# Sums divided, residual added and rows normalised inside the experts' block, in three parts

## The diff under test

The block of `divide_and_add` is gone. In `experts` VectorE takes the reciprocal of the weight sums, then per tile one fused multiply-and-add and one statistics instruction. Tiles 0 to 3 are done before the first pair; 4 to 21 between the additions of the first pair; 22 to 48 between those of the second. Each part has its own variance, root (on ScalarE) and reciprocal. The load of `xtab` is in three pieces, the second behind the weights of expert 1 and the third behind those of expert 4. Weights are issued expert by expert, and TensorE awaits each expert's in the first pair. Tile 49 is dropped; the last pair has one tile. The second pair and the last but one are unrolled on VectorE and ScalarE.

```diff
-        X = acc[:, :, 0:C]
-        experts(nc, sb, pb, sem, gated, ident, X, out, Wr, br, fW1, fb1, fg1, fbe1, fm1, fv1,
+        experts(nc, sb, pb, sem, gated, ident, acc, xtab, out, Wr, br, fW1, fb1, fg1, fbe1, fm1, fv1,
...
-def divide_and_add(nc, sb, sem, acc, small, xtab):
-
-    ctx = ExitStack()
-    with ctx:
-        parts = 5
-        K = NT // parts
-        xm = [sb(f"d_x{n}", [P, K, C], F32, at=ctx) for n in range(parts)]
-        s_x = [sem(f"d_x_loaded{n}") for n in range(parts)]
-        s_dve = sem("d_dve_b")
-        with nc.Block() as block:
-            @block.sync
-            def _(sp):
-                for n in range(parts):
-                    sp.dma_start(xm[n][:, :, :], xtab[n * K * P:(n + 1) * K * P, :].rearrange(
-                        "(k p) c -> p k c", p=P)).then_inc(s_x[n], 16)
-
-            @block.vector
-            def _(dve):
-                ch = Count(dve, s_dve)
-                ch.link(dve.tensor_scalar(small[:, :, 0:1], acc[:, :, C:C + 1], 1.0e-30, None, ALU.max))
-                ch.link(dve.reciprocal(small[:, :, 0:1], small[:, :, 0:1]))
-                for n in range(parts):
-                    part = acc[:, n * K:(n + 1) * K, 0:C]
-                    ch.link(dve.tensor_tensor(part, part, bcast(small[:, n * K:(n + 1) * K, 0], C), ALU.mult))
-                    dve.wait_ge(s_x[n], 16)
-                    ch.link(dve.tensor_tensor(part, part, xm[n][:, :, :], ALU.add))
-
-
...
-        divide_and_add(nc, sb, sem, acc, small, xtab)
...
+PARTS = ((0, 4), (4, 22), (22, NT - 1))
...
+        X = acc[:, :, 0:C]
+        den, xm = t("f_den", [P, NT]), t("f_xm", [P, NT - 1, C])
...
+        s_x = [sem(f"f_x_loaded{n}") for n in range(len(PARTS))]
+        s_we = [sem(f"f_weights_loaded{e}") for e in range(NX)]
...
+                def stream(n):
+                    a, b = PARTS[n]
+                    sp.dma_start(xm[:, a:b, :], xtab[a * P:b * P, :].rearrange("(k p) c -> p k c", p=P)).then_inc(s_x[n], 16)
+
+                def weights(e):
+                    for to, w in ((w1, fW1), (w2, fW2), (wo, fWo)):
+                        sp.dma_start(to[:, e, :, :], w[e].rearrange("(a p) n -> p a n", p=P)).then_inc(s_we[e], 16)
+
+                stream(0)
...
-                for to, w in ((w1, fW1), (w2, fW2), (wo, fWo)):
-                    for e in range(NX):
-                        sp.dma_start(to[:, e, :, :], w[e].rearrange("(a p) n -> p a n", p=P)).then_inc(s_ld, 16)
+                for e in range(NX):
+                    weights(e)
+                    if e in (1, 4):
+                        stream(1 + e // 4)
...
-                tile_statistics(dve, X, st, 0, NT, s_st)
-                dve.wait_ge(s_st, NT)
-                mean_and_variance(dve, ch, st, mean[:, :], rs[:, :])
-                dve.sem_inc(s_var, 1)
-                dve.wait_ge(s_vroot, 1)
-                ch.link(dve.reciprocal(rs[:, :], var[:, :]))
+                ch.link(dve.tensor_scalar(den[:, :], acc[:, :, C], 1.0e-30, None, ALU.max))
+                ch.link(dve.reciprocal(den[:, :], den[:, :]))
+
+                def streamed(tiles):
+                    for k in tiles:
+                        n = [k in range(*part) for part in PARTS].index(True)
+                        dve.wait_ge(s_x[n], 16)
+                        dve.scalar_tensor_tensor(out=X[:, k, :], in0=X[:, k, :], scalar=den[:, k:k + 1], in1=xm[:, k, :],
+                                                 op0=ALU.mult, op1=ALU.add).then_inc(s_den, 1)
+                        dve.wait_ge(s_den, k + 1)
+                        dve.bn_stats(st[:, k, :], X[:, k, :]).then_inc(s_st, 1)
+
+                def spread_of(n):
+                    cut = slice(*PARTS[n])
+                    dve.wait_ge(s_st, PARTS[n][1])
+                    mean_and_variance(dve, ch, st[:, cut, :], mean[:, cut], rs[:, cut])
+                    dve.sem_inc(s_var, 1)
+
+                def scales(n):
+                    cut = slice(*PARTS[n])
+                    dve.wait_ge(s_vroot, n + 1)
+                    ch.link(dve.reciprocal(rs[:, cut], var[:, cut]))
+
+                streamed(range(*PARTS[0]))
+                spread_of(0)
+                scales(0)
...
-                dve.wait_ge(s_ld, 27 * 16)
-
...
+                def normalised(i, tiles=2):
 
                     gated(dve, "dve", s_xt, i + 1)
-                    for u in range(2):
+                    for u in range(tiles):
...
+                def pair(i, part=0, first=False, tiles=2, ahead=2):
 
                     if not first:
                         add_output(i + (-1), NX - 2)
...
+                        add_output(i, e, tiles)
                         if e == 1:
-                            both = X[:, bass.ds(i * 2, 2), :]
+                            both = X[:, bass.ds(i * 2, tiles), :]
                             dve.wait_ge(s_b, i + 1)
-                            ch.link(dve.tensor_tensor(both, both, pT[:, :, :], ALU.add))
+                            ch.link(dve.tensor_tensor(both, both, pT[:, 0:tiles, :], ALU.add))
                             dve.sem_inc(s_br, 1)
-                        if e == 2 and not last:
-                            normalised(i + 1)
+                        if e == 2 and ahead:
+                            normalised(i + 1, ahead)
+                        if part:
+                            a, b = PARTS[part]
+                            streamed(range(a + (b - a) * e // 6, a + (b - a) * (e + 1) // 6))
+                    if part:
+                        spread_of(part)
 
                 dve.sem_inc(s_xt, 1)
                 normalised(0)
-                pair(0, first=True)
-                with dve.Fori(1, PAIRS - 1) as i:
-                    ch.enter(i + (-1), 2 + 6 + 1 + 2 * NX)
+                pair(0, part=1, first=True)
+                scales(1)
+                pair(1, part=2)
+                scales(2)
+                with dve.Fori(2, PAIRS - 2) as i:
+                    ch.enter(i + (-2), 2 + 6 + 1 + 2 * NX)
                     pair(i)
-                ch.leave(PAIRS - 2)
-                pair(PAIRS - 1, last=True)
-                add_output(PAIRS - 1, NX - 2)
-                add_output(PAIRS - 1, NX - 1)
+                ch.leave(PAIRS - 4)
+                pair(PAIRS - 2, ahead=1)
+                pair(PAIRS - 1, tiles=1, ahead=0)
+                add_output(PAIRS - 1, NX - 2, 1)
+                add_output(PAIRS - 1, NX - 1, 1)
                 dve.sem_inc(s_done, 1)
 
...
-                act.wait_ge(s_var, 1)
-                act.activation(var[:, :], rs[:, :], ACT.Sqrt).then_inc(s_vroot, 1)
+                def roots(n):
+                    cut = slice(*PARTS[n])
+                    act.wait_ge(s_var, n + 1)
+                    act.activation(var[:, cut], rs[:, cut], ACT.Sqrt).then_inc(s_vroot, 1)
+
+                roots(0)
...
                 pair(0, first=True)
-                with act.Fori(1, PAIRS - 1) as i:
+                roots(1)
+                pair(1)
+                roots(2)
+                with act.Fori(2, PAIRS - 2) as i:
                     pair(i)
-                pair(PAIRS - 1, last=True)
-                relu(PAIRS - 1, NX - 1, pH2, h2, 1, s_h2, s_y, s_a2)
+                pair(PAIRS - 2, ahead=1)
+                pair(PAIRS - 1, tiles=1, ahead=0)
+                relu(PAIRS - 1, NX - 1, pH2, h2, 1, s_h2, s_y, s_a2, 1)
...
-                pe.wait_ge(s_ld, 27 * 16)
...
+                def layer(i, e, w, h_of, p, waits, done, tiles):
                     for s, v in waits:
                         gated(pe, "pe", s, v)
                     for m in range(2):
                         for c in range(2):
-                            mm = pe.matmul(p[e % 2][:, m, :], w[:, e, c, m * P:m * P + P], h_of(c), start=c == 0, stop=c == 1)
+                            mm = pe.matmul(p[e % 2][:, m, 0:tiles * P], w[:, e, c, m * P:m * P + P], h_of(c), start=c == 0, stop=c == 1)
                     mm.then_inc(done, 1)
...
+                def output(i, e, tiles=2):
                     gated(pe, "pe", s_a2, i * NX + (e + 3))
                     gated(pe, "pe", s_yr, i * NX + (e + 1))
-                    for u in range(2):
+                    for u in range(tiles):
                         for c in range(2):
                             mm = pe.matmul(pY[e % 2][:, u, :], h2[:, e % 2, c, u * P:u * P + P], wo[:, e, c, :],
                                            start=c == 0, stop=c == 1)
...
+                def pair(i, first=False, tiles=2, ahead=2):
                     for e in range(NX):
+                        if first:
+                            pe.wait_ge(s_we[e], 3 * 16)
                         if e == 0:
                             gated(pe, "pe", s_xt, i + 2)
-                        first_layer(i, e)
+                        first_layer(i, e, tiles)
                         if e == 0:
-                            for u in range(2):
+                            if first:
```

(101 more changed lines are left out.)

## What the kernel has to compute

```python
xn = _layernorm(x)
x = x + gnn(xn, src, dst, ...) + mix(xn, ...)     # gnn ends in a softmax-weighted sum over each node's edges
x = x + ffn(_layernorm(x), ...)

def ffn(x, Wr, br, W1, b1, g1, be1, m1, v1, W2, b2, g2, be2, m2, v2, Wo, bo):
    feat = jnp.mean(x, axis=0)                    # over a leading axis of length 1
    w = softmax(feat @ Wr + br)                   # one weight per node and expert
    h = relu(bn(einsum('bfd,edh->bfeh', x, W1) + b1, ...))
    h = relu(bn(einsum('bfeh,ehk->bfek', h, W2) + b2, ...))
    y = einsum('bfeh,ehd->bfed', h, Wo) + bo
    return einsum('bfed,fe->bfd', y, w)
```

## Where the time went without the edit

| | |
|---|---|
| time, median of 3 runs | 6261.07 us (6257.98 to 6265.99) |
| profiled execution, its own time | 6261.69 us |
| its span in the profile | 6260.0 us |
| PE busy over the span | 5067.6 us (81%) |
| DVE busy | 3659.9 us (58%) |
| ACT busy | 2773.9 us (44%) |
| POOL busy | 3297.1 us (53%) |

### Its profile

How to read it: one execution, slowest core, us unless ns; L and a number is a source line. 1 busy time by engine, 2 the same in 40 slices (tenths; PEclk the granted TensorE clock), 3 DMA queues, 4 the chain that set the end, 5 groups by cost and what they waited for, 6 DMA issues and landing times. The chain is left out here.

```text
span 6260.0 us, 140135 instructions
## 1 busy us (share of the span) xinstructions
PE 5067.6 (81%) x33230; PEld 3614.6 (58%) x33230; DVE 3659.9 (58%) x7385; ACT 2773.9 (44%) x6841; POOL 3297.1 (53%) x3539
## 2 busy tenths in 40 slices
PE   5794777887877788769588888888888859999999
PEld 3693443444433444348466666656666638888888
DVE  5787777767677666658665556666565552222222
ACT  4001455555555555420355555555555523333333
POOL 5401777777777777620477777777777720000000
PEclk9896999999999999989799999999999969999999
DMA  6551333333333333348233333333333340000000
GB/s 214 142 181 60 110 110 110 110 109 111 111 110 111 111 110 109 98 106 280 80 115 114 114 114 114 115 114 114 114 115 114 114 118 6 6 5 7 5 7 6
DMA packets 292027, 627.86 MB, mean 100 GB/s; under 512 B 80837, under 2 KB 159427, under 8 KB 291848
## 3 DMA queue, kind: packets, MB, share of 16 engines
q0 software_dynamic: 160832, 428.90, 23.9%
q1 hardware_dynamic: 116820, 195.26, 9.5%
q10 hardware_dynamic: 14328, 3.14, 0.7%
HBM read 582.16 MB, written 44.88 MB: 100 GB/s over the span
## 5 line engine op out<-in xcount | busy, mean ns | idle before, releaser
L891 POOL DMA_INDIRECT g_row<-ztab,g_idx x1616 | 1544.1, 955 | 488.1 <-issue 432.5
L891 POOL DMA_INDIRECT w_row<-ztab,w_idx x1616 | 1532.5, 948 | 486.5 <-issue 427.1
L1351 PE MATMUL w_ps<-w_scaled,w_onehot 128*128 128x257 f32 x3232 | 1123.5, 439 | 355.7 <-ACT w_scaled L1283 244.1
L979 ACT ACTIVATE g_scaled<-g_row,ex 128x128 f32<-128x128 f32 x3232 | 1081.0, 393 | 643.1 <-DMA g_row<-ztab,g_idx 607.5
L1025 PE MATMUL g_ps<-g_scaled,g_onehot 128*128 128x258 f32 x3232 | 1017.6, 427 | 224.5 <-ACT g_scaled L979 103.0
L1283 ACT ACTIVATE w_scaled<-w_row,ex 128x256 f32<-128x256 f32 x1616 | 812.2, 508 | 870.1 <-DMA w_row<-ztab,w_idx 865.5
L1427 DVE TENSOR_TENSOR acc<-acc,w_ps 128x257 f32 x1616 | 681.5, 422 | 763.7 <-PE w_ps L1351 682.3
L1025 PEld LDWEIGHTS g_ps<-g_scaled,g_onehot 128*128 128x128 f32 x3232 | 591.5, 203 | 798.0 <-ACT g_scaled L979 466.7
L1118 DVE TENSOR_TENSOR acc<-acc,g_ps 128x258 f32 x1616 | 683.0, 423 | 565.1 <-PE g_ps L1025 378.8
L1351 PEld LDWEIGHTS w_ps<-w_scaled,w_onehot 128*128 128x128 f32 x3232 | 530.3, 202 | 679.4 <-ACT w_scaled L1283 539.5
L1722 DVE SCALAR_TENSOR_TENSOR acc<-f_pY,f_wt,acc 128x256 f32 (+1 forms) x400 | 175.2, 479 | 842.8 <-PE f_pY L1857 842.8
(11 more groups left out here) (432 smaller groups left out, 6365.8 us busy)
## 6 DMA issues: line engine op xcount, KB each, us to landing
l_loa<-src_lo_d SPq DMA_DIRECT2D x101, 512.0 KB
l_lob<-src_lo_d SPq DMA_DIRECT2D x101, 512.0 KB
g_row<-ztab,g_idx POOLq DMA_INDIRECT x1616
w_row<-ztab,w_idx POOLq DMA_INDIRECT x1616
xtab<-acc SPq DMA_DIRECT2D x1, 6400.0 KB, 22.3
ztab<-zs SPq DMA_DIRECT2D x50, 128.0 KB
g_x<-xtab SPq DMA_DIRECT2D x50, 128.0 KB
ztab<-z_zs SPq DMA_DIRECT2D x50, 128.0 KB
```

The source lines that it names most:

```text
L891: pool.indirect_dma_start(G[n][:, :], None, ztab, bass.IndirectOffsetOnAxis(ap=idx[:, slot, first + n:first + n + 1], axis=0)).then_inc(s_ ...
L979: ins = act.activation(GS[:, m, h * w:h * w + w], G[m][:, h * w:h * w + w], ACT.Copy, scale=T["ex"][:, bass.ds(at + n, 1), h])
L1351: pe.matmul(ps[n % NB][:, :], OH[:, m, :], GS[:, m, :], start=True, stop=True).then_inc(s_mm, 1)
```

## Expected

VectorE was taken to bound the kernel up to the experts' first matmul, TensorE after it. The terms -47.7, -17 and +3 us summed to -62, giving 6199 us, range 6188 to 6216.

## Timing with the edit

The changed kernel takes 6190.61 us (median of 4 runs, 6184.74 to 6194.51) against 6261.38 us before (median of 4).

What follows compares the result with a forecast made beforehand.

Steps and rivals of the forecast that it cites:

- Two things bound the kernel in turn: From 5065.78 to 5131.20 us VectorE's path to the experts' first matmul; from there TensorE, busy 48.00 of 48 us.
- The first matmul comes 47.7 us earlier: Head of the experts: four tiles end near 5074, small operations take 9 us, first matmul near 5083.5, 47.7 us earlier.
- 3 us are lost in the second pair: Second pair: late tiles and an addition meet an expert's 5.2 us pace; ScalarE waits for roots, TensorE behind; 3 us, estimated.
- The last pair gives 19 us, of which 17 are counted: Last pair with one tile: 12 us from layer groups, 7 us from output groups; 17 counted, for exposed ScalarE latency.
- the 2 us set aside for ScalarE's latency: Last pair: shorter groups expose ScalarE's latency, so of 19 us gained only 17 are counted.
- The strongest way to slower: Loads, weights and code fetches collide, late additions hold TensorE some 40 us in each first pair; 6280 us; slower 0.02.
- The terms: Whole kernel: first matmul -47.7 us, last pair -17, second pair's loss +3; sum -62.

## Review

### Why the prediction was right

Forecast were 6199 us, within 6188 to 6216, and faster; measured were 6190.61 us, within the range and 8 us under its likeliest value.

**The main cause.** VectorE's path ahead of the experts' first matmul shrank from 65.4 to 15.7 us, because 45 of 49 tiles are scaled, added and measured while TensorE works on the first two pairs, and because TensorE begins with the first expert's weights. With all 49 tiles put ahead of the first pair, the rest as changed, the kernel took 6229.0 us, ratio 0.9954 against 0.9886, and its first matmul came 41.5 us later after the first division instruction. With all weights awaited before the first pair it took 6222.75 us, and the first matmul came 29.8 us later; by an estimate some half of that is the wait for the later pieces of `xtab`, which lie in the queue ahead of the last weights. Undoing either of the two gives back more than half of the 49.7 us. The two losses are not to be added: they come to 71.3, more than there is. The second cause is the last pair with one tile: 19.7 us by the traces.

**Two things bound the kernel in turn: VectorE up to the first matmul, TensorE after it.** Right. TensorE stayed busy for 47.98 of 48 us and 43.77 of 44 in the first two pairs, with VectorE's busy time beside it raised from 8.85 of 48 to 23.59 of 48 and 30.76 of 44. The page of the Trainium skill "DMA: Bandwidth & Descriptors" says under "Rules for kernel authors" to issue a load early and to await it late. By that rule, the trace agrees: one wait for the weights of all eight experts cost 29.8 us when it was put back.

**The first matmul comes 47.7 us earlier.** It was 49.7 us earlier, counted from the first division instruction. The steps were right, and all three terms a little too long: the first piece of `xtab` came 4.06 us after the first division instruction (4.2 forecast), four tiles took 3.52 us (4 forecast, at 0.93 a tile where it was 0.85; the two instructions overlap a little), the small operations 8.1 us (9 forecast, as over 50 columns where they now have 4), and the sum of the three, 5083, had been rounded up by another 0.5.

**What the fused pass gives.** The prediction did not price it apart from the place. Compared with the run that kept the old head and had only the shorter last pair, the run with all tiles ahead of the first pair spent 8.0 us less in the head (57.23 against 65.25). By the profiles, the old passes cost 0.57 us a tile (ten of 2.83 over 50 tiles) and the statistic 0.46, together 1.03, and the new pair of instructions 0.85: some 9 us over 50 tiles, an estimate that leaves the waits for loads aside.

**3 us are lost in the second pair, as ScalarE waits in order for the roots and TensorE behind it.** The mechanism was right and showed once, at the second root only: TensorE waited 2.31 us for ScalarE's rectifier. But 1.28 us of it is a table load ahead of the rectifier, which the prediction did not have; without it VectorE's late tiles would have cost about 1.0 us. The load runs in each of the 21 passes of ScalarE's loop, and the later ones cost next to nothing: nineteen pairs took 852.69 us against 852.57 before.

The 24 pairs took 4.73 us longer, not 3, and 2.3 us of it are TensorE's clock. From the first matmul to the third group of eight matmul instructions it took 8.66 us in the changed kernel (5079.32 to 5087.98) and 6.37 before. The granted clock was 0.50 up to 5087, eight microseconds after the first matmul, where before it was 0.96 in the window from 5135 to 5137, four to six after it. This term was missing; whether the change causes it or only this execution had it, one profile cannot tell. So the term of 3 us came out near the measured 4.7 in part by luck: 1.0 us has the forecast cause.

**The last pair gives 19 us, of which 17 are counted.** It gave 19.7, and 0.4 more at the tail. The groups of eight matmul instructions of a layer fell to 0.111 us an instruction (0.12 assumed), and the 2 us set aside for ScalarE's latency were 1.4 (1.03 for the routing weights, 0.39 ahead of the last output). With the one-tile last pair alone the kernel took 6234.97 us, ratio 0.9966 (0.9953 to 0.9978).

**The strongest way to slower**, loads colliding and VectorE's late additions holding TensorE for some 40 us in each of the first two pairs, did not come. Loads ran at 344 to 395 GB/s through the first pair, up to about 5106 us, and TensorE did not wait there for a weight.

**What is left over.** The terms make 65.0 us where 61.7 were forecast, 3.3 of the 8 us. By the medians the kernel is 70.8 us faster, 5.7 more than the terms. Of these, 2.15 lie in code ahead of the change, and 3.6 in the profiled execution of the changed kernel, which at 6194.51 us was the slowest of its four (median 6190.61). Neither is explained by the change: the changed kernel's four runs cover 9.8 us, and in the five profiled executions the same code ahead of the change ended anywhere from 5059.84 to 5065.78 us. Why it does so was not tried.

### What to carry to other kernels

Where one engine prepares all tiles in a stage of its own and another then works for long on a few at a time, read how long the first is idle in each round of the second: prepare only what the first round needs, and put the rest into those idle times. Do the loads in the same way and at the same time: a single wait for everything was free as long as the preparation came last (the loads had ended by 5126 us, the first pair was normalised from 5128.13 on), and cost 29.8 us once it did not. And look at the engine that executes in order between the two, here ScalarE with its root: what it waits for stalls what stands behind it in its program, and a table load may be added inside the loop that follows (1.28 us in each of 21 passes here, of which only the first held TensorE up).

### What the runs showed of the hardware that was not expected

TensorE's clock did not come back alike when work began again. It stood at 0.50 (1.2 GHz) when the first pair began, before and after the change. The first eight 256-column instructions took 3.51 to 3.75 us in all five profiles; the second eight took 3.76 us in the changed kernel and 1.97 in the three other runs and in the kernel before. The stretches ahead were not alike: from its last matmul on the gathered sums to this first group TensorE had 17.7 us with little work in the changed kernel, and 47.5 to 67.1 in the others; and only in the changed kernel did the loads still run beside the group. Neither was tried apart, and each kernel has one profile. Windows of the changed kernel:

```profile
5083.00:5085.00 2.00, 2.00 (x11) 1.91 (x10) 0.34 (x2) 1.76 (x3) 0.00 (x0) 0.50 1.08 382
5085.00:5087.00 2.00, 2.00 (x6) 1.64 (x5) 0.69 (x4) 0.76 (x2) 0.00 (x0) 0.50 1.10 366
5087.00:5089.00 2.00, 2.00 (x8) 1.63 (x8) 0.00 (x0) 0.66 (x2) 0.00 (x0) 0.72 1.10 348
```

And after a wait of 2.31 us at the third pair, the changed kernel went on at full clock (1.96 us for eight), while the kernel with all weights awaited took 3.64 after a wait of 2.28. Windows of the changed kernel around its wait, and after it:

```profile
5175.60:5178.00 2.40, 0.09 (x2) 0.12 (x2) 1.43 (x6) 2.39 (x5) 0.00 (x0) 1.00 0.00 0
5178.00:5180.00 2.00, 2.00 (x10) 1.77 (x11) 0.00 (x0) 1.55 (x5) 0.00 (x0) 1.00 0.00 0
```

Windows of the kernel with all weights awaited:

```profile
5198.00:5200.00 2.00, 2.00 (x11) 1.67 (x9) 1.41 (x8) 0.28 (x2) 0.00 (x0) 1.00 0.00 0
5200.00:5202.50 2.50, 0.28 (x2) 0.00 (x0) 1.67 (x6) 2.49 (x4) 0.00 (x0) 1.00 0.00 0
5202.50:5204.50 2.00, 1.95 (x5) 1.62 (x6) 0.00 (x0) 1.68 (x5) 0.00 (x0) 0.51 0.00 0
5204.50:5206.50 2.00, 2.00 (x8) 1.66 (x7) 0.00 (x0) 0.15 (x1) 0.00 (x0) 0.64 0.00 0
```

There the clock fell to 0.51 after TensorE had been busy for 0.28 of 2.50 us, and this cost 1.7 us; in the changed kernel it stayed at 1.00 after 0.09 of 2.40. The page "TensorE: Matmul & The Clock Gate" of the Trainium skill has in its Part 1 that the array's clock knows two levels, 1.2 and 2.4 GHz. By that, the trace agrees: groups of eight took 1.9 to 2.0 us or 3.5 to 3.8. Values between, as 0.64 and 0.72, are means of windows in which it changed.

The same load did not run at the same rate in two kernels. With all tiles ahead, the three pieces of `xtab` ran at 380 to 389 GB/s, by slices of 2.25 us, and the weights behind them at 298 to 366; with the old block of `divide_and_add` kept, the same `xtab` in five pieces ran at 348 to 355. The page "DMA: Bandwidth & Descriptors" of the Trainium skill gives about 358 GB/s as the limit of one core in its Specifications, and says under "Measured" that this is each core's share while both cores that share the memory load. By that, the trace agrees: here one core runs, and 389 GB/s were had. What makes the difference between the two kernels was not tried, and it costs nothing where VectorE is the slower of the two.
